# Graph network with edge-conditioned messages: nine of fourteen source tiles picked by TensorE in every chunk, half of the key one-hots from ScalarE

### What does this kernel compute?

```python
w = relu(edgefeats @ fnet_w1 + fnet_b1) @ fnet_w2 + fnet_b2
W = w.reshape(-1, 16, 16)
for _ in range(2):
    xj = hx[edge_src]                                # the rows in question
    m = einsum('ei,eio->eo', xj, W)
    agg = segment_sum(m, edge_dst) * inv_deg[:, None]
    hx = gru_cell(agg, hx, ...)
```

### Which lines change?

Even chunks gather five tiles and pick nine, as odd ones did before; VectorE makes only the first of the two one-hots, and ScalarE makes the second as Relu(1 - |key - row|) in two activations, through a new buffer. TensorE waits for both one-hots, and its first pick of a round stands behind the wait for `gates_kept`.

```diff
-POOL_T = (6, 5)
+POOL_T = (5, 5)
...
+        key_far = [carve(EC // 2).bitcast(f16) for s in range(2)]
...
             def load_keys(g, c, r):
                 if later(c, 4):
                     sp.wait_ge(key_hot_ready, c + (g * CHUNKS - 3))
+                    sp.wait_ge(key_far_made, c + (g * CHUNKS - 3))
...
+            def make_high_hot(g, c, s, r, n):
+
+                w = (CH - POOL_T[s]) * P
+                act.wait_ge(key_row_in[r], (n + g * SLOT_USES[r]) * 16)
+                if later(c, 2):
+                    act.wait_ge(high_hot_ready, c + (g * CHUNKS - 1))
+                nc.scalar.activation(key_far[s][:, 0:w], key_row[r][:, 0:w], ACT.Abs, bias=keys[:, 1:2], scale=-1.0).then_inc(key_far_made, 1)
+                act.wait_ge(key_far_made, c + (1 + g * CHUNKS))
+                if later(c, 2):
+                    act.wait_ge(pick_done, pairs_until(g, c) - PAIRS)
+                nc.scalar.activation(key_hot[s][:, EC:EC + w], key_far[s][:, 0:w], ACT.Relu,
+                                     bias=ones[:, 0:1], scale=-1.0).then_inc(high_hot_ready, 1)
...
+                        if g == 0:
+                            make_high_hot(0, 0, 0, 0, 1)
+                            make_high_hot(0, 1, 1, 1, 1)
                         copy_window(g, 0, 0)
 
                         def step(c, s, r, n):
+                            if within(c, 2):
+                                make_high_hot(g, c + 2, s, (r + 2) % 4, n + (r + 2) // 4)
                             if later(c, 2):
                                 copy_slots(g, c - 2, s)
                             copy_sums(g, c, s)
...
                         copy_slots(g, CHUNKS - 1, 1)
+                        if g == 0:
+                            make_high_hot(1, 0, 0, 0, 1)
+                            make_high_hot(1, 1, 1, 1, 1)
...
-                for a in range(KEYS):
-                    last = nc.vector.tensor_scalar(key_hot[s][:, a * EC:a * EC + w], key_row[r][:, 0:w], keys[:, a:a + 1], None, ALU.is_equal)
-                last.then_inc(key_hot_ready, 1)
+                nc.vector.tensor_scalar(key_hot[s][:, 0:w], key_row[r][:, 0:w], keys[:, 0:1], None, ALU.is_equal).then_inc(key_hot_ready, 1)
...
             def pick(g, c, s):
                 pe.wait_ge(key_hot_ready, c + (1 + g * CHUNKS))
+                pe.wait_ge(high_hot_ready, c + (1 + g * CHUNKS))
...
                         pe.wait_ge(parts_ready, g + 1)
+                        pe.wait_ge(gates_kept, g + 1)
                         pick(g, 0, 0)
-                        pe.wait_ge(gates_kept, g + 1)
```

More of the change, by code:

```diff
@@ L226, in gnn_kernel @@
         key_row_in = [sem(f"key_row_in{s}") for s in range(4)]
+        key_far_made = sem("key_far_made")
         key_hot_ready = sem("key_hot_ready")
+        high_hot_ready = sem("high_hot_ready")
         hidden_in = [sem(f"hidden_in{s}") for s in range(4)]
@@ L398, in _ @@
                                 sp.wait_ge(key_hot_ready, CHUNKS - 2 + c + 1)
+                                sp.wait_ge(key_far_made, CHUNKS - 2 + c + 1)
                                 load_keys(1, c, c)
```

### What does the profiler show before the change?

The page is one execution under the profiler, slowest core; times in us unless marked ns, Lnnn a source line. Parts: engine busy times, 40 slices in busy tenths (PEclk is TensorE's granted clock), DMA queues, the critical chain, the costliest instruction groups (busy, mean ns, idle before and its releaser), DMA issues.

```text
span 1252.9 us, 66321 instructions
## 1 busy us (share of the span) xinstructions
PE 1083.1 (86%) x26578; PEld 970.2 (77%) x26579; DVE 1104.4 (88%) x2018; ACT 309.3 (25%) x878; POOL 618.5 (49%) x642
## 2 busy tenths in 40 slices
PE   1888888677799999999999986999999999999974
PEld 1656565466688899999989975888998988998873
DVE  8899999754899999999999984999999999999963
ACT  0677667500111111121112111111111111111111
POOL 0000000000677777777777730777777777777710
PEclk9898999877899999999999995999999999999985
DMA  2222222211233233223223311232223322333300
GB/s 67 77 91 88 91 91 90 94 37 63 57 78 74 71 78 81 71 73 83 73 71 79 80 38 49 60 79 76 71 72 82 76 71 71 86 72 71 78 7 7
DMA packets 74219, 88.51 MB, mean 71 GB/s; under 512 B 17639, under 2 KB 58656, under 8 KB 74144
## 3 DMA queue, kind: packets, MB, share of 16 engines
q1 hardware_dynamic: 53728, 82.13, 21.4%
q0 software_dynamic: 20416, 5.27, 4.8%
HBM read 72.73 MB, written 14.60 MB: 70 GB/s over the span
## 4 chain that ended last, share of the span: by engine, by line
PE 66%; issue 4%; DVE 3%; ACT 0%; DVEq 0%
PE psum L1018 40%; PE psum L1035 13%; PE psum L1040 4%; PE psum L1050 4%; PE psum L1155 2%; PE psum L1067 1%; PE psum L1060 1%; PE psum L1052 1%; DVE arena L741 1%; PE psum L945 0%; DVE arena L720 0%; DVE arena L715 0%; DVE arena L909 0%; DVEq L667 0%; PE psum L952 0%
## 5 line engine op out<-in xcount | busy, mean ns | idle before, releaser
L428 POOL DMA_INDIRECT arena<-table_dram,arena x638 | 618.2, 969 | 578.5 <-DVE arena L679 362.7
L1018 PE MATMUL psum<-rings,arena 128*128 128x208 bf16 (+1 forms) x5916 | 531.8, 250 | 11.1 <-DVE arena L687 5.8
L1018 PEld LDWEIGHTS psum<-rings,arena 128*128 128x128 bf16 x5916 | 504.5, 98 | 25.2 <-issue 12.8
L715 DVE TENSOR_TENSOR arena<-psum,arena 128x416 f32<-128x416 f32 x522 | 263.2, 558 | 26.1 <-PE psum L1018 21.8
L720 DVE TENSOR_REDUCE arena<-arena 128x128 f32<-128x1664 f32 x116 | 231.3, 1994 | 4.0
L1035 PE MATMUL psum<-arena 128*32 128x24 f32 x12992 | 171.4, 193 | 16.5 <-DVE arena L741 6.1
L741 DVE TENSOR_TENSOR arena<-arena,psum 128x1344 f32<-128x1344 f32 x116 | 179.0, 1543 | 4.9 <-ACT psum L472 2.5
L1035 PEld LDWEIGHTS psum<-arena 128*32 128x32 f32 x12992 | 144.3, 109 | 35.7 <-issue 26.4
L456 ACT ACTIVATE arena<-psum 128x416 f32 x272 | 146.9, 540 | 61.8 <-ACT arena L456 37.4
L490 ACT ACTIVATE arena<-psum 84x16 f32<-84x16 f32 x116 | 20.9, 181 | 448.6 <-PE psum L1060 448.6
L478 ACT ACTIVATE arena<-psum 128x420 f32<-128x420 f32 x116 | 60.5, 521 | 273.2 <-PE psum L1040 273.2
(11 more groups left out here) (152 smaller groups left out, 779.7 us busy)
## 6 DMA issues: line engine op xcount, KB each, us to landing
arena<-hidden_dram SPq DMA_DIRECT2D x116, 224.0 KB, 2.5
arena<-keys_dram SPq DMA_DIRECT2D x58, 288.0 KB
arena<-keys_dram SPq DMA_DIRECT2D x58, 256.0 KB
hidden_dram<-fresh SPq DMA_DIRECT2D x68, 192.0 KB, 1.9
arena<-table_dram,arena POOLq DMA_INDIRECT x638
edges_sb<-in_edge_t SPq DMA_DIRECT2D x68, 78.0 KB
table_dram<-rings SPq DMA_DIRECT2D x4, 200.0 KB, 1.9
fresh<-in_dst SPq DMA_DIRECT2D x1, 408.0 KB
```

The costliest lines, as they stand in the source:

```text
L428: pool.indirect_dma_start(out=xsrc[r][:, j, :], out_offset=None, in_=rows[ph], in_offset=bass.IndirectOffsetOnAxis(ap=idx[r][:, j:j + 1], ...
L715: nc.vector.tensor_tensor(picked[:, j:j + m, :, :], pick_bank[j // 2][:, 0:m * LOWS * FEAT].rearrange("p (j b f) -> p j f b", j=m, f=FEAT) ...
L1018: last = mm(pick_bank[j // 2][:, at:at + (t1 - t0) * FEAT], key_hot[s][:, a * EC + j * P:a * EC + (j + 1) * P], parts[:, k, t0:t1, :], sta ...
```

### How long did it take before?

| | before |
|---|---|
| median of 3 runs | 1259.57 us (1258.58 to 1268.72) |
| the profiled execution: time, span | 1254.72 us, 1252.9 us |
| busy: PE, DVE, ACT, POOL | 1083.1, 1104.4, 309.3, 618.5 us |
| chain that ended last: PE, issue, DVE | 66%, 4%, 3% of the span |
| picks, L1018 PE, 5916 matmuls | 531.8 us busy |
| evictions of picks with the mask, L715 DVE | 263.2 us in 522 of two tiles (and some of one) |
| reductions, L720 DVE | 231.3 us in 116 |
| key one-hots, L687 DVE | 107.3 us in 232, 506 ns each |
| gathers, L428 POOL | 618.2 us in 638 |

### What was predicted before the run?

The prediction took TensorE to set the pace in both message-passing stages. Its picks add 30 us, the stage starts 2 us each, and relieved waits may return 3 us: 1290 us expected, range 1280 to 1299 us.

### Did it help?

Run time went up by 1.8%.

The kernel after takes 1283.36 us (median of 6 runs, 1279.02 to 1285.92), the kernel before 1259.07 us on the same chips (6 runs). The ratio is 1.0183, with a 95% interval of 1.0156 to 1.021: about 23 us slower, 20 to 26 us by the interval. The profiled execution took 1284.62 us, its span is 1282.8 us, 29.9 us more than the span before. That pair of executions lies further apart than the medians do, 29.9 us against 24 (the one before was among its fastest), so a sum over two whole traces comes out a few microseconds high.

A forecast was written before the change was run, and what follows sets the result against it.

The forecast's parts named there:

- TensorE leads: Both message-passing stages: TensorE and VectorE nearly full, TensorE sets the pace; in the second VectorE waits 12.7 us for picks.
- The strongest rival: Message-passing stages: TensorE's busy time hides waits for VectorE, which then leads; 25 us come off, 1235 us; faster chance 0.03.
- Six more matmuls: Picks of every other chunk: one more tile, 4.81 us for 4.29, 0.52 us in each of 58 chunks, +30 us.
- TensorE's issue gaps: TensorE in the message-passing stages: its gaps are mostly issue gaps, which lighter work elsewhere does not fill; no size given.
- ScalarE's two passes: Each chunk: two passes over 1,152 elements, at most 1.4 us each, 2.9 us both, fit ScalarE's 4.2 us wait.
- VectorE's 25 us net: VectorE's chunk work: one-hots free 54 us, evictions and reductions of 58 tiles take 29 back; 25 us become idle time.
- The first one-hots: Start of each stage: the first two one-hots stand in the way, an estimated 2 us a stage.
- Relieved waits: Waits relieved by the change, place not named: may give back 3 us.

### Why was the prediction right, and why its sum came out high?

The main cause of the outcome: the change gives TensorE, the engine that leads in both rounds of messages, six more matmuls in every other chunk, and that is the loss, as far as the runs resolve it. With nine tiles picked in every chunk and nothing moved to ScalarE the kernel took 1.0198 of the time before, with both parts of the change 1.0183. Without five of those six matmuls the changed kernel fell by 22 us to 1261.35 us, 1.0016 of the kernel before. With the one-hot moved and the six matmuls merely done twice on a tile that was there already, it took 1.0201.

The prediction was 1290 us, in a range of 1280 to 1299 us, slower by over 1% with a chance of 0.93. Measured were 1283.36 us, 24 us above the kernel before instead of 30. Point by point:

- TensorE leads, since VectorE waits for it and the chain of waits runs along it. Right. Of two engines that are 96% and 98% busy the fuller one was not the leading one: taking a one-hot per chunk off VectorE lowered its busy time from 353 to 337 us of 360 and changed the time by a ratio of 1.0002 (0.9985 to 1.0019). The strongest rival, that VectorE leads once it is loaded and the time falls to 1235 us, goes with that.
- Six more matmuls are 0.52 us in each of 58 chunks, +30 us. Right inside the rounds: the picks grew from 4.29 to 4.81 us in those chunks, and in the two executions that were profiled, one of each kernel, the rounds took 13.4 and 17.1 us longer, 30.5 in all. The five matmuls that were taken away again gave 22 us for 25 us of shorter picks. This price does not hold in every program: in the kernel before, the same six matmuls done twice in even chunks lengthened the rounds by 19 us and the time by 12, and the same in odd chunks too added 27 and 32 us.
- TensorE's issue gaps, which lighter work elsewhere does not fill. Right for VectorE's work: with the one-hot moved off it, TensorE stood idle in the two rounds for 39.4 us, where it had been 40.8.
- ScalarE's two passes fit into its wait. Right: 1.24 and 1.26 us, 2.5 us together for a bound of 2.9, and 1.4 us of the wait are left. They delay VectorE's widening by 30 us in all, but TensorE waited for widenings only 3.3 us, where it had waited 6.1.
- VectorE's 25 us net become idle time. Right in what they are worth, and near as a sum, by errors that cancel: the one-hots freed 48 us and not 54, since the one that stays covers nine tiles in every chunk, evictions and reductions took 32 us back and not 29, and the index copies for fewer gathers, which the prediction left out, came to 11 us less. The busy time fell by only 7.7 us, as VectorE's instructions overlap less now.
- The first one-hots stand in the way at the start of each round, 2 us a round. Not borne out in the traces: from the first cast of the table to the first widening the first round took 1.3 us longer, and the step from the last widening of the first round to the first of the second took 2.2 us less (45.0 for 47.2 us).
- Relieved waits give back 3 us. Not shown as a term of their own: the move of the one-hot alone gave nothing.

By the medians, six or seven of the predicted microseconds did not come. The two profiled executions do not lack them in the matmuls' term: their rounds are 30.5 us apart, the start before the first widening is 3.3 us longer, the step between the rounds 2.2 us shorter and the stretch behind the last widening 1.7 us shorter. In that step the granted clock had a mean of 0.60 before and of 0.66 after: after the last picks of the first round had ended, at 742.0 us, it stood at 0.50 (1.2 GHz) from 745.8 to 783.3 us before, and after picks that ended at 759.9 us it stood there from 770.6 to 797.9 us in the kernel after. Over whole runs the mean clock was 0.954 with the change and 0.946 without, which by the spread of the kernel before (0.8 us for each 0.001) goes with about 5 us, an estimate. Outside the rounds the prediction had no term but the starts. That the clock saved these microseconds is argued from this spread and not shown, as no run held the clock fixed. What also stays open is why two copies of the same loop in one program differ by 0.6 to 0.7 us in a turn of four chunks.

### What carries over to other kernels?

When two engines are both nearly full, look for the one that the other waits for, and price the change on that one alone: here the transfer of work off VectorE was worth nothing, and the matmuls added to TensorE were paid. Test which engine leads by giving it a little more of its own work without touching the others, and give it twice or in two programs: here six more matmuls in every other chunk cost 12 us, the same in the remaining chunks 32, and the first run alone would have misled. Before such a difference is called slack, compare the stage itself and the clock outside it: inside the rounds the two additions cost 19 and 27 us. Moving a tile from an engine that was half idle (GpSimd's gather) to the one that led was a loss here whatever was freed elsewhere.

### What did the runs show of the hardware?

The same 348 matmuls, six more in every other chunk, lengthened the two rounds by 19 us in one program, by 27 us when added to it once more, and by 25 us in a program in which one of VectorE's one-hots had gone to ScalarE. The rate of the picks was the same in all of them, 4.81 us for 54, at a granted clock of 1.00 (2.4 GHz) in these stretches. A regular gap of TensorE comes once in four chunks, as often as the loop turns; from the timeline of the kernel after:

```profile
1004.87 0.35 PE L1075 MATMUL psum<-arena,w2q 128*32 128x84 f32 x2
1005.54 0.28 PE L1092 MATMUL psum<-arena 84*16 84x64 f32 x2 [0.32 <-issue]
```

The Trainium skill (Runtime: NRT & Kernel Launch, Instruction fetch mechanics) says that a taken branch whose target lies outside the pages at hand stalls the engine until they are fetched. This gap is not such a fetch by DMA: the view of the queues from 880 to 1220 us of the same trace has no transfer of instructions (the two queues below carry all the packets), while the gap comes in every turn, 0.31 to 0.44 us long.

```profile
DMA packets 19712, 24.89 MB, mean 73 GB/s; under 512 B 4928, under 2 KB 14080, under 8 KB 19712
## 3 DMA queue, kind: packets, MB, share of 16 engines
q1 hardware_dynamic: 12672, 23.07, 23.6%
q0 software_dynamic: 7040, 1.82, 6.4%
```

At the end of the loop it may hold. In the kernel before, TensorE stood for 2.66 us near the end of the second round, and the view of 1190 to 1192.9 us has the first instruction transfer since 860 us:

```profile
1192.86 5.09 PE L1018 MATMUL psum<-rings,arena 128*128 128x192 bf16 x38 [2.66 <-issue]
```

```profile
q8 instruction: 1, 0.02, 2.0%
```

No run took the loop away, so that the fetch is the cause there is not shown, and what the gap of 0.32 us waits for stays open.
